# Norms of two layers made unit by unit, a first block swept one layer at a time, row tails behind two tallies, two late blocks instead of three

## The chip, the cores and the metric

One core of a Trainium2 chip runs the whole program. The metric is the device time of one execution in microseconds, as the median of several runs. A profiled execution of the same kernel is slower by a few microseconds, so its own time stands beside its span below.

## What is computed

Four graph layers over 4096 nodes with 64 features share one dense 4096 x 4096 float32 matrix `adj` (64 MiB). Each layer takes `h = relu(layernorm(x))` and adds something to `x`:

```
h0: x += 1 - 0.1*h0 - 0.01*sum(h0 * (adj @ h0))       # layer 0
h1: x += (adj @ h1) @ weight                            # layer 1
h2: x += adj @ (h2 @ W) + b                             # layer 2
h3: x += d_edge*edge_output + d_node*node_output        # layer 3: two GRU cells on masked sums of adj
```

Layer 3 uses `(adj > 0) @ h3`, and needs how many entries of each row are above zero; a sign count over the whole matrix decides whether a second path for negative entries runs (it does not with these inputs). In the row layout that the kernel uses, the row sum of layer 0 and the constant 1 shift every feature of a row alike, and a layernorm takes them out again. So the norms of layers 0 and 1 both come from `x` and `h0` alone, before any product with `adj`, and the products of layers 0 and 1 can share one pass over the matrix.

## The kernel before, in words

`adj` is cut into 8 blocks of 512 rows (its columns in the transposed matmul), and each block into 4 units of 2 MiB (8 chunks of 128 x 512). The matrix is streamed three times through a ring of 6 slots: pass 0 for layers 0 and 1, pass 1 for layer 2, pass 2 for layer 3. The last six units of a pass stay in the ring for the next pass, so 26 units are loaded in each of passes 1 and 2. All loads are issued by SP in a fixed order (L251 to L266); each waits until the unit that lay in its slot before has been used by TensorE (`used`), counted by VectorE (`tallied`) and by ScalarE (`signed`).

- TensorE sweeps a unit with 8 matmuls. `sweep` (L338) uses 64 columns of rows, and the even and odd chunks go to two halves of the array's columns. `wide_sweep` (L347) uses 128 columns, two layers at once.
- Pass 0 before: `first_units` (L355) sweeps units 0 to 5 with layer 0's rows as they land (L369), then the same six with layer 1's rows (L375). Blocks 0 and 1 keep their layers in separate banks. Blocks 2 and 5 (`PUT_OFF`) take layer 1 alone in pass 0; their layer 0 is done in pass 1 by a wide sweep. The other blocks are swept wide.
- At a block's end ScalarE copies the sums out (`save`, L616), TensorE multiplies them by a small weight (`tail12`, L301, issued after the first unit of the next block), and VectorE adds them to `x`, makes the norm of the next layer and its rows (`tail1`, L835 in pass 0, `tail2`, L849 in pass 1).
- Norms of layers 0 and 1: VectorE makes statistics (`group_squares`, L758), ScalarE the root (L595), VectorE the scale (`group_scales`, L773), ScalarE the rows, one ACTIVATE for each of 32 tiles (`group_rows`, L598). Before, layer 0 goes first in five groups of tiles, then layer 1 in four, and `h0_ready` and `h1_ready` count groups.
- Tallies: VectorE counts the positive entries of each unit (`tally_unit`, L798, two operations of 4 chunks each, L809 and L811), and folds them at a block's end (L815 to L819). Blocks in `LATE` are counted in pass 1 instead. ScalarE sums signs of every unit in pass 0 (`signs`, L606, two ACTIVATEs, L613).
- ScalarE's and VectorE's queues run in written order. Before, ScalarE does `save`, then `signs`, then the root for the block's tail at a block's first unit (L716 to L722), and VectorE does `tail1(b-1)` ahead of block b's first tally (L1092 to L1098). In pass 1 VectorE does `tail2(i)` and then the late tallies (L1102 to L1105).

Of the kernel before, what the change touches and what calls it, by code (L numbers as in the profile page):

```python
# [11 lines left out]
ALU = mybir.AluOpType  # L12
# [13 lines left out]
UC = 8  # L26
NSLOT = 6
GROUPS = ((0, 2), (2, 8), (8, 16), (16, 24), (24, 32))
# [8 lines left out]
LATE = (5, 4, 3)  # L37
PUT_OFF = (5, 2)

FIRST_SWEEP = (0, 1, 2, 3, 4, 5)  # L40
SECOND_SWEEP = (0, 4, 1, 5, 2, 3)
# [42 lines left out]
def gnn_stack(nc, x, at, weights, biases, out):  # L84
# [13 lines left out]
    turn = {n: k for k, n in enumerate(SECOND_SWEEP)}  # L98
# [6 lines left out]
    with ExitStack() as ctx:  # L105
# [3 lines left out]
        def sem(name):  # L109
# [18 lines left out]
                          for k in range(4))  # L128
# [19 lines left out]

        spans = (*GROUPS, *((u * UC, (u + 1) * UC) for u in range(UN)))
        NORMS = len(spans)  # L150
        halves, group_st = (work[:, lo:lo + NORMS * LG * k].rearrange("p (n t k) -> p n t k", n=NORMS, k=k)
                            for lo, k in ((0, 6), (NORMS * LG * 6, 7)))
# [90 lines left out]
        def _(sp):  # L243
# [7 lines left out]
            for i, (n, slot, before) in enumerate(loads):  # L251
# [48 lines left out]
        def _(pe):  # L300
            def tail12(p, i):  # L301
# [5 lines left out]
                for it in range(IT):  # L307
                    cols = slice(it * P, (it + 1) * P)
                    both, first, second = (PS[:, TAIL, it * P + lo:it * P + hi] for lo, hi in ((0, 2 * D), (0, D), (D, 2 * D)))
                    if p == 0 and b < 2:  # L310
# [44 lines left out]
            def first_units():  # L355
                n_part = UC // FIRST_PARTS
                for n in FIRST_SWEEP:
                    _, b, u, slot = uses[n]
                    if n > 0:
                        wait_unit(pe, n)  # L360
                    for q in range(UC):
                        c = u * UC + q
                        if n == 0 and q % n_part == 0:
                            pe.wait_ge(part_loaded[q // n_part], 16)
                        for g, (lo, _) in enumerate(GROUPS):
                            if b == 0 and lo == c:
                                pe.wait_ge(h0_ready, g + 1)
                        half = slice(D * (q % 2), D * (q % 2) + D)
                        pe.matmul(PS[half, 2 * b, :], H0[:, c, :], ring[:, slot, q, :],  # L369
                                  start=u == 0 and q < 2, stop=u == UN - 1 and q >= UC - 2)  # L370
                for n in SECOND_SWEEP:
                    _, b, u, slot = uses[n]
                    if b == 0:
                        pe.wait_ge(h1_ready, u + 1)
                    sweep(2 * b + 1, H1, n, u == 0, u == UN - 1).then_inc(used, 1)  # L375

            def pass0():
                first_units()
                for n in range(len(FIRST_SWEEP), PER):
                    _, b, u, _ = uses[n]  # L380
                    wait_unit(pe, n)
                    if b >= 4 and u == 0:
# [9 lines left out]
                    if b == 1 and u == 2:  # L392
                        weight_products()
                        tail12(0, 0)
                    if b > 1 and u == 0:
                        tail12(0, b - 1)

            def pass1():
                for k in range(PER):
# [22 lines left out]
                    if i > 0 and j == 0:  # L422
                        tail12(1, i - 1)
                    if i == 6 and j == 0:
                        sum_counts()
                    if i == 7 and j == 0:
# [159 lines left out]
        def _(act):  # L586
# [5 lines left out]
            def group_deviations(n):  # L592
                act.wait_ge(var_ready, n + 1)
                k = spans[n][1] - spans[n][0]
                nc.scalar.activation(group_st[:, n, 0:k, 4], group_st[:, n, 0:k, 3], ACT.Sqrt, bias=eps_sb[:],  # L595
                                     scale=1.0 / D).then_inc(std_ready, 1)

            def group_rows(n):  # L598
                act.wait_ge(scale_ready, n + 1)
                lo, hi = spans[n]  # L600
                for t in range(lo, hi):
                    ins = nc.scalar.activation((H0, H1)[n >= len(GROUPS)][:, t, :], X[:, t, :], ACT.Relu,  # L602
                                               bias=group_st[:, n, t - lo, 6:7], scale=group_st[:, n, t - lo, 5:6])
# [566 lines left out]
```

## Time and profile before

| | us |
|---|---|
| median of 3 runs | 624.91 (624.55 to 626.8) |
| the profiled execution | 628.74 |
| its span | 626.6 |
| pass 0, to the first matmul of pass 1 (L416) | 242.67 |
| pass 1, to the first matmul of pass 2 (L471) | 153.76 |
| pass 2 | 230.17 |

The span runs from the first to the last instruction; 2.1 us of the profiled time lie around it. The stage bounds are starts of matmuls in the timeline. Mean granted TensorE clock: 0.98.

### The profile page before, as it was taken

How to read it: one execution, taken by the hardware profiler on the slowest of the kernel's cores; microseconds unless marked ns; L12 is line 12 of the kernel's file. 1: busy time of each engine (PE TensorE's matmuls, PEld its weight loads, DVE VectorE, ACT ScalarE, POOL GpSimd, SP SyncE). 2: the span in 40 equal slices, each digit the busy share in tenths (PEclk: the TensorE clock that was granted, in tenths of full speed). 3: DMA queues.
4: the chain of work that ended last, by engine and by line, in shares of the span. 5: the costliest groups of instructions: out<-in, count | busy, mean ns of one | idle time of the engine just before them, and what ended most of it. 6: DMA issues, size and time to landing. Idle time of an engine off the chain costs nothing.

```text
span 626.6 us, 6605 instructions
## 1 busy us (share of the span) xinstructions
PE 583.4 (93%) x2362; PEld 258.6 (41%) x2362; DVE 381.3 (61%) x753; ACT 221.5 (35%) x335; POOL 20.1 (3%) x46
## 2 busy tenths in 40 slices
PE   4689969799999999999999997999999999999993
PEld 1123433344434444344334432345455454555551
DVE  5892198922025879339898742545675848557573
ACT  5893394766689662000000000012231312213132
POOL 0000000000000000000000000001010102010100
PEclk9899989799999999999999999999999999999997
DMA  8947658899898601999978998287887979797000
GB/s 330 428 200 280 256 218 319 324 424 426 315 354 322 249 0 39 429 430 430 404 271 303 391 427 366 67 339 282 324 323 295 330 287 353 291 344 300 8 9 8
DMA packets 13524, 180.06 MB, mean 287 GB/s; under 512 B 1584, under 2 KB 1712, under 8 KB 2736
## 3 DMA queue, kind: packets, MB, share of 16 engines
q1 hardware_dynamic: 13104, 178.55, 72.9%
q0 software_dynamic: 384, 1.05, 0.4%
q8 instruction: 20, 0.33, 0.2%
q14 instruction: 16, 0.13, 0.1%
HBM read 178.54 MB, written 1.05 MB: 287 GB/s over the span
## 4 chain that ended last, share of the span: by engine, by line
PE 77%; DMA 10%; DVE 7%; ACT 3%; SPq 1%; issue 1%; DVEq 0%; ACTq 0%; POOL 0%
PE PS L351 26%; PE PS L471 18%; DMA ring<-in_at 10%; PE PS L484 10%; PE PS L416 7%; PE PS L343 7%; DVE tally L811 4%; PE PS L453 2%; PE PS L447 2%; ACT pos L613 2%; PE PS L459 2%; PE PS L314 1%; PE PS L316 1%; PE PS L438 1%; PE PS L369 1%
## 5 line engine op out<-in xcount | busy, mean ns | idle before, releaser
L351 PE MATMUL PS<-ring,H_buf 128*128 128x512 f32 x384 | 169.7, 601 | 0.1
L811 DVE SCALAR_TENSOR_TENSOR tally<-ring,tally 128x2048 bf16<-128x2048 f32 x56 | 128.4, 2292 | 4.9 <-issue 0.4
L613 ACT ACTIVATE pos<-ring 128x2048 fp32r<-128x2048 f32 x64 | 122.3, 1911 | 5.1
L471 PE MATMUL PS<-ring,H_buf 128*64 128x512 f32 x512 | 116.9, 598 | 1.4 <-issue 1.4
L351 PEld LDWEIGHTS PS<-ring,H_buf 128*128 128x128 f32 x384 | 73.2, 193 | 92.1 <-issue 91.1
L912 DVE TENSOR_SCALAR pos<-ring 128x1024 fp32r<-128x1024 f32 x128 | 81.3, 692 | 33.4 <-PE PS L484 28.5
L416 PE MATMUL PS<-ring,H_buf 128*64 128x512 f32 x384 | 85.0, 595 | 3.3 <-DMA ring<-in_at 3.2
L484 PE MATMUL PS<-pos,H3HL 128*128 128x512 f32 x256 | 67.9, 407 | 0.0
L343 PE MATMUL PS<-ring,H_buf 128*64 128x512 f32 x288 | 64.0, 602 | 0.0
L471 PEld LDWEIGHTS PS<-ring,H_buf 128*64 128x64 f32 x512 | 34.0, 136 | 67.7 <-issue 67.6
L484 PEld LDWEIGHTS PS<-pos,H3HL 128*128 128x128 f32 x256 | 45.8, 188 | 21.6 <-issue 11.5
L839 DVE TENSOR_TENSOR X<-X,PS 128x256 f32<-128x256 f32 x8 | 3.3, 418 | 79.3 <-PE PS L316 43.0
L589 ACT ACTIVATE st<-st,eps_sb 128x4 f32<-128x4 f32 x16 | 4.8, 297 | 129.5 <-DVE st L749 129.5
L416 PEld LDWEIGHTS PS<-ring,H_buf 128*64 128x64 f32 x384 | 26.5, 137 | 56.6 <-issue 50.0
L369 PE MATMUL PS<-ring,H_buf 128*64 128x512 f32 x96 | 26.7, 704 | 17.5 <-ACT H_buf L602 8.8
L343 PEld LDWEIGHTS PS<-ring,H_buf 128*64 128x64 f32 x288 | 20.6, 139 | 40.8 <-issue 40.5
L622 ACT COPY saved<-PS 128x512 f32<-128x512 f32 x14 | 8.1, 582 | 76.7 <-PE PS L416 40.5
L282 POOL TENSOR_SCALAR_AFFINE_SELECT ring<-ring 128x128 f32<-128x128 f32 x32 | 13.2, 446 | 529.3 <-PE PS L416 378.9
L855 DVE TENSOR_TENSOR X<-X,PS 128x256 f32<-128x256 f32 x8 | 3.4, 421 | 40.8 <-PE PS L314 33.5
L602 ACT ACTIVATE H_buf<-X,work 128x64 f32<-128x64 f32 x64 | 22.1, 427 | 2.7 <-DVE work L777 2.6
L369 PEld LDWEIGHTS PS<-ring,H_buf 128*64 128x64 f32 x96 | 7.4, 158 | 36.0 <-issue 22.7
L650 ACT ACTIVATE T<-PS,pr 128x192 f32<-128x192 f32 x32 | 10.9, 422 | 25.6 <-DVE pr L936 24.0
(127 smaller groups left out, 367.5 us busy)
## 6 DMA issues: line engine op xcount, KB each, us to landing
ring<-in_at SPq DMA_DIRECT2D x83, 2048.0 KB, 8.9
ring<-in_at SPq DMA_DIRECT2D x4, 512.0 KB, 7.9
W<-in_weights SPq DMA_DIRECT2D x1, 1076.0 KB, 14.8
out<-X POOLq DMA_DIRECT2D x8, 128.0 KB, 4.6
X<-in_x SPq DMA_DIRECT2D x1, 768.0 KB, 6.6
X<-in_x SPq DMA_DIRECT2D x1, 256.0 KB, 3.2
T<-in_biases SPq DMA_DIRECT2D x1, 225.0 KB, 15.9
```

What stands on the lines that cost most here:

```text
L282: ins = nc.gpsimd.affine_select(out=A, in_=A, compare_op=ALU.not_equal, fill=0.0, base=0, pattern=[[-1, P]], channel_multiplier=1)
L343: ins = pe.matmul(PS[half, bank, :], rows[:, u * UC + q, :], ring[:, slot, q, :], start=first and q < 2, stop=last and q >= UC - 2)
L351: ins = pe.matmul(PS[:, bank, :], H_buf[:, u * UC + q, (0, D)[k - 1]:(2 * D, 3 * D)[k - 1]], ring[:, slot, q, :], start=first and q == 0, ...
L369: pe.matmul(PS[half, 2 * b, :], H0[:, c, :], ring[:, slot, q, :], start=u == 0 and q < 2, stop=u == UN - 1 and q >= UC - 2)
L416: ins = pe.matmul(PS[half, 4 + i % 2, :], H2[:, c, :], ring[:, slot, q, :], start=j == 0 and q < 2, stop=j == UN - 1 and q >= UC - 2)
L447: pe.matmul(G4[:, it, 0:HID], hT[half, it // 2, :], whid_sb[half, :], start=False, stop=False, skip_group_check=True)
L471: ins = pe.matmul(PS[half, ACC_A, :], H3[:, u * UC + q, :], ring[:, slot, q, :], start=j == 0 and q < 2, stop=j == UN - 1 and q >= UC - 2)
L484: ins = pe.matmul(PS[:, ACC_P, :], H3HL[:, u * UC + q, :], pos[:, (k * UC + q) % POS, :], start=j == 0 and q == 0, stop=j == UN - 1 and q ...
L602: ins = nc.scalar.activation((H0, H1)[n >= len(GROUPS)][:, t, :], X[:, t, :], ACT.Relu, bias=group_st[:, n, t - lo, 6:7], scale=group_st[: ...
L613: nc.scalar.activation(pos[:, 0:4, :], ring[:, uses[n][3], h * 4:h * 4 + 4, :], ACT.Sign, accum_out=sgn_col[:, 2 * n + h:2 * n + h + 1]).t ...
L811: ins = dve.scalar_tensor_tensor(tally4[:], A, 0.0, tally4[:], ALU.is_gt, ALU.add)
L912: dve.tensor_scalar(pos[:, at_:at_ + 2, :], ring[:, slot, q:q + 2, :], 0.0, None, ALU.is_gt).then_inc(masked, 1)
```

## The change

The five groups of layer 0's norms and the four of layer 1's become eight groups of one unit each, in the order `NORMS`, and layer 1's of a unit follows soon behind its layer 0's. Rows are counted tile by tile: each of the 64 ACTIVATEs increments `h0_ready` or `h1_ready`, and each matmul of block 0 waits for its own tile's count. Block 0 alone is swept one layer at a time, in the order `SWEEPS`, and block 1 becomes a wide block (its `tail12` too). The order in which slots are given back becomes that of the units. In pass 0 `tail1(b-1)` moves behind the tallies of block b's first two units, and ScalarE's root for it behind the signs of the second. `LATE` loses block 3, so its four tallies move from pass 1 to pass 0; the late tallies come three behind each `tail2` instead of four, and the summing of the counts comes one block earlier in pass 1.

```diff
-GROUPS = ((0, 2), (2, 8), (8, 16), (16, 24), (24, 32))
+NORMS = ((0, 0), (0, 1), (1, 0), (0, 2), (1, 1), (0, 3), (1, 2), (1, 3))
-LATE = (5, 4, 3)
+LATE = (5, 4)
-FIRST_SWEEP = (0, 1, 2, 3, 4, 5)
-SECOND_SWEEP = (0, 4, 1, 5, 2, 3)
+SWEEPS = ((0, 0), (0, 1), (1, 0), (1, 1), (0, 2), (1, 2), (0, 3), (1, 3))
...
-                        sp.wait_ge(used, turn.get(before, before) + 1)
+                        sp.wait_ge(used, before + 1)
...
-            def first_units():
+            def first_block():
...
+                for layer, u in SWEEPS:
+                    slot = uses[u][3]
+                    if u > 0:
+                        wait_unit(pe, u)
                     for q in range(UC):
                         c = u * UC + q
+                        if u == 0 and q % n_part == 0:
                             pe.wait_ge(part_loaded[q // n_part], 16)
+                        pe.wait_ge((h0_ready, h1_ready)[layer], c + 1)
                         half = slice(D * (q % 2), D * (q % 2) + D)
+                        ins = pe.matmul(PS[half, layer, :], (H0, H1)[layer][:, c, :], ring[:, slot, q, :],
+                                        start=u == 0 and q < 2, stop=u == UN - 1 and q >= UC - 2)
+                    if layer == 1:
+                        ins.then_inc(used, 1)
...
-                    if b == 1:
-                        sweep(2, H0, n, False, u == UN - 1)
-                        ins = sweep(3, H1, n, False, u == UN - 1)
-                    elif b in PUT_OFF:
+                    if b in PUT_OFF:
                         ins = sweep(4 + b % 2, H1, n, u == 0, u == UN - 1)
...
-                    if b == 1 and u == 2:
+                    if n == UN:
                         weight_products()
-                        tail12(0, 0)
-                    if b > 1 and u == 0:
+                    if u == 0:
                         tail12(0, b - 1)
...
+                for q in range(UC):
+                    nc.scalar.activation((H0, H1)[layer][:, u * UC + q, :], X[:, u * UC + q, :], ACT.Relu,
+                                         bias=group_st[:, n, q, 6:7], scale=group_st[:, n, q, 5:6])\
+                        .then_inc((h0_ready, h1_ready)[layer], 1)
...
+            for first in (0, 1, 2, 4, 6, 7):
+                both = range(first, first + 2 if first in (2, 4) else first + 1)
+                for n in both:
+                    group_deviations(n)
+                for n in both:
+                    group_rows(n)
...
-                if b > 0 and u == 0:
+                if b > 0 and u == 1:
                     deviations(norms_before(0, b - 1), IT)
...
+            for first in (0, 1, 2, 4, 6, 7):
+                both = range(first, first + 2 if first in (2, 4) else first + 1)
+                for n in both:
+                    group_squares(n)
+                for n in both:
+                    group_scales(n)
             for n in range(PER):
                 b, u = divmod(n, UN)
-                if b > 0 and u == 0:
-                    tail1(b - 1)
                 if b not in LATE:
                     tally_unit(n)
-                if n == 5:
+                if b > 0 and u == 1:
+                    tail1(b - 1)
+                if n == UN + 1:
                     take_products()
...
-                for n in late[max(0, 4 * i - 3):max(0, 4 * i + 1)]:
+                for n in late[max(0, 3 * i - 2):max(0, 3 * i + 1)]:
                     tally_unit(n)
```

In the new `group_squares` a layer-1 norm first waits for its unit's eight rows of layer 0 and updates `X` with them (L791's operation); a layer-0 norm waits for its part of `x`.

## Rows read from the trace of the kernel before

**Rows 1.** Busy time by stage: stretch, length, engines (instructions), granted clock, DMA share, GB/s

```profile
0.00:43.70 43.70, 26.17 (x96) 7.42 (x98) 32.88 (x141) 33.53 (x82) 0.69 (x6) 0.96 0.85 343
43.70:118.90 75.20, 65.14 (x288) 26.59 (x285) 47.41 (x55) 45.12 (x50) 0.00 (x0) 0.94 0.68 260
118.90:242.67 123.77, 123.77 (x338) 54.44 (x337) 61.18 (x81) 82.19 (x89) 0.00 (x0) 0.98 0.71 283
242.67:396.43 153.76, 149.02 (x612) 59.24 (x611) 98.68 (x144) 7.54 (x17) 1.03 (x4) 1.00 0.87 355
```

**Rows 2.** Timeline of TensorE at the start: start, length, what [idle before, releaser]

```profile
17.85 5.35 PE L369 MATMUL PS<-ring,H_buf 128*64 128x512 f32 x16 [2.22 <-DMA ring<-in_at]
25.96 3.65 PE L369 MATMUL PS<-ring,H_buf 128*64 128x512 f32 x16 [2.76 <-DMA ring<-in_at]
```

**Rows 3.** Timeline of TensorE where a block's sums were late

```profile
90.95 0.69 PE L311 MATMUL PS<-W,saved 128*128 128x64 f32 x2 [6.09 <-ACT saved L620]
...
117.22 1.92 PE L314 MATMUL PS<-W,saved 128*128 128x64 f32 x8 [3.97 <-ACT saved L622]
```

**Rows 4.** Busy time by stretch, columns as in rows 1, behind the first late sums

```profile
90.90:96.50 5.60, 5.55 (x22) 4.20 (x24) 5.44 (x3) 4.01 (x4) 0.00 (x0) 0.50 0.98 369
```

**Rows 5.** Timeline of TensorE: three narrow units, four wide ones, one tail

```profile
175.30 10.52 PE L343 MATMUL PS<-ring,H_buf 128*64 128x512 f32 x48
...
193.56 27.68 PE L351 MATMUL PS<-ring,H_buf 128*128 128x512 f32 x64
221.09 1.05 PE L316 MATMUL PS<-W,saved 128*128 128x128 f32 x8
```

**Rows 6.** Timeline: one norm of eight tiles from statistics to rows, and L791

```profile
8.46 1.10 DVE L762 BATCH_NORM_STATS2 work<-X 128x6 f32<-128x64 f32 x8
...
10.58 0.29 ACT L595 ACTIVATE work<-work,eps_sb 128x8 f32<-128x8 f32 x1
...
11.39 2.76 ACT L602 ACTIVATE H_buf<-X,work 128x64 f32<-128x64 f32 x8 [0.52 <-DVE work L777]
...
18.24 0.69 DVE L791 SCALAR_TENSOR_TENSOR X<-H_buf,X 128x512 f32<-128x512 f32 x1
```

**Rows 7.** Timeline of VectorE: first tallies of blocks, later tallies, first steps of tails

```profile
80.32 1.23 DVE L809 TENSOR_SCALAR tally<-ring 128x2048 bf16<-128x2048 f32 x1
...
101.21 0.41 DVE L839 TENSOR_TENSOR X<-X,PS 128x256 f32<-128x256 f32 x1
...
107.07 1.23 DVE L809 TENSOR_SCALAR tally<-ring 128x2048 bf16<-128x2048 f32 x1
...
108.37 16.55 DVE L811 SCALAR_TENSOR_TENSOR tally<-ring,tally 128x2048 bf16<-128x2048 f32 x7
...
126.89 0.41 DVE L839 TENSOR_TENSOR X<-X,PS 128x256 f32<-128x256 f32 x1
```

**Rows 8.** Timeline of ScalarE: two signs in a row, and a save

```profile
37.82 1.91 ACT L613 ACTIVATE pos<-ring 128x2048 fp32r<-128x2048 f32 x1
...
39.90 1.91 ACT L613 ACTIVATE pos<-ring 128x2048 fp32r<-128x2048 f32 x1
...
116.60 0.57 ACT L622 COPY saved<-PS 128x512 f32<-128x512 f32 x1
```

**Rows 9.** Timeline of TensorE at the end of pass 1

```profile
386.50 3.65 PE L416 MATMUL PS<-ring,H_buf 128*64 128x512 f32 x16 [1.24 <-DMA ring<-in_at]
391.37 3.65 PE L416 MATMUL PS<-ring,H_buf 128*64 128x512 f32 x16 [1.22 <-DMA ring<-in_at]
...
396.43 1.94 PE L471 MATMUL PS<-ring,H_buf 128*64 128x512 f32 x8 [1.40 <-issue]
```

**Rows 10.** Page, DMA issues (KB, us to landing) and groups (busy, mean ns, idle before)

```profile
L484 PE MATMUL PS<-pos,H3HL 128*128 128x512 f32 x256 | 67.9, 407 | 0.0
...
L369 PEld LDWEIGHTS PS<-ring,H_buf 128*64 128x64 f32 x96 | 7.4, 158 | 36.0 <-issue 22.7
...
ring<-in_at SPq DMA_DIRECT2D x83, 2048.0 KB, 8.9
```

More of the change, by code:

```diff
@@ L147, in gnn_stack @@
         TH = work[:].rearrange("p (k t d) -> p k t d", k=2, t=IT)
[L149 to L152, printed above, removed]
+        halves, group_st = (work[:, lo:lo + len(NORMS) * UC * k].rearrange("p (n t k) -> p n t k", n=len(NORMS), k=k)
+                            for lo, k in ((0, 6), (len(NORMS) * UC * 6, 7)))
         st = sb("st", [P, 5, LG])
@@ L309, in tail12 @@
                     both, first, second = (PS[:, TAIL, it * P + lo:it * P + hi] for lo, hi in ((0, 2 * D), (0, D), (D, 2 * D)))
-                    if p == 0 and b < 2:
+                    if p == 0 and b == 0:
                         pe.matmul(first, saved[:, 0, cols], i2_sb, start=True, stop=True)
@@ L364, in first_units @@
                             pe.wait_ge(part_loaded[q // n_part], 16)
-                        for g, (lo, _) in enumerate(GROUPS):
-                            if b == 0 and lo == c:
-                                pe.wait_ge(h0_ready, g + 1)
+                        pe.wait_ge((h0_ready, h1_ready)[layer], c + 1)
                         half = slice(D * (q % 2), D * (q % 2) + D)
-                        pe.matmul(PS[half, 2 * b, :], H0[:, c, :], ring[:, slot, q, :],
-                                  start=u == 0 and q < 2, stop=u == UN - 1 and q >= UC - 2)
@@ L377, in pass0 @@
             def pass0():
-                first_units()
-                for n in range(len(FIRST_SWEEP), PER):
+                first_block()
+                for n in range(UN, PER):
                     _, b, u, _ = uses[n]
                     wait_unit(pe, n)
-                    if b >= 4 and u == 0:
+                    if b >= 3 and u == 0:
                         pe.wait_ge(acc_saved, b - 1)
-                    if b == 1:
-                        sweep(2, H0, n, False, u == UN - 1)
-                        ins = sweep(3, H1, n, False, u == UN - 1)
-                    elif b in PUT_OFF:
+                    if b in PUT_OFF:
@@ L423, in pass1 @@
                         tail12(1, i - 1)
+                    if i == 5 and j == 0:
+                        sum_counts()
                     if i == 6 and j == 0:
-                        sum_counts()
-                    if i == 7 and j == 0:
                         sum_below()
@@ L599, in group_rows @@
                 act.wait_ge(scale_ready, n + 1)
[L600 to L603, printed above, removed]
-                ins.then_inc((h0_ready, h1_ready)[n >= len(GROUPS)], 1)
+                layer, u = NORMS[n]
+                for q in range(UC):
+                    nc.scalar.activation((H0, H1)[layer][:, u * UC + q, :], X[:, u * UC + q, :], ACT.Relu,
+                                         bias=group_st[:, n, q, 6:7], scale=group_st[:, n, q, 5:6])\
+                        .then_inc((h0_ready, h1_ready)[layer], 1)
             def signs(n):
@@ L756, in norm_b, with group_squares @@
                                                 ALU.max, ALU.mult)
-            def group_squares(n, lo, hi):
-                k = hi - lo
-                for t in range(lo, hi):
-                    dve.bn_stats(halves[:, n, t - lo, :], X[:, t, :])
+            def group_squares(n):
+                layer, u = NORMS[n]
+                t = slice(u * UC, (u + 1) * UC)
+                if layer == 0:
+                    dve.wait_ge(x_loaded[0 if u == 0 else 1], 16)
+                else:
+                    dve.wait_ge(h0_ready, (u + 1) * UC)
+                    dve.scalar_tensor_tensor(X[:, t, :], H0[:, t, :], -B_CONST, X[:, t, :], ALU.mult, ALU.add)
+                    dve.drain()
+                for q in range(UC):
+                    dve.bn_stats(halves[:, n, q, :], X[:, u * UC + q, :])
                 dve.drain()
-                part, g = (lambda c: halves[:, n, 0:k, c]), (lambda c: group_st[:, n, 0:k, c])
+                part, g = (lambda c: halves[:, n, :, c]), (lambda c: group_st[:, n, :, c])
                 dve.tensor_tensor(g(1), part(1), part(4), ALU.subtract)
```

61 lines of the change are left out of this document (11 added, 50 removed).

## The prediction, made before the kernel ran

> **What bounds the kernel now.** I read the busy time by stage first [rows 1]: TensorE is busy for the whole of 118.9 to 242.67, for 149.0 of pass 1's 153.8 us, but for only 26.2 of the first 43.7 us and 65.1 of the next 75.2. So from 118.9 on only less matmul work, or work begun earlier, can move the end; the time that can be won lies before 118.9. The timeline of TensorE says what it waited for there. At the start each unit's landing: unit 2's sweep begins at 25.96, after 2.76 us of idling for its DMA [rows 2]. Later the save of a block's sums, twice: 6.09 and 3.97 us [rows 3]. Behind the first of these the clock stood at 0.50, the lower level of 1.2 GHz, for 5.6 us [rows 4]; behind 2.76 us it did not, since the next unit took 3.65 us, full rate [rows 2]. The timelines of VectorE and ScalarE then give the prices of what stands in front of a save [rows 6 to 8].
>
> **Prices.** A narrow unit is 10.52/3 = 3.5 us, a wide one 27.68/4 = 6.9, a tail on TensorE 1.05 [rows 5]. So block 1 wide costs what two narrow sweeps cost: that edit moves order, not work. A norm's statistics take 10.58 - 8.46 = 2.1 us, 0.7 more for layer 1, root and scale 11.39 - 10.58 = 0.8, eight rows 2.76 [rows 6]. A tally is 16.55/7 x 2 = 4.7 us (3.7 for a block's first), a block of four with its fold 126.89 - 107.07 = 19.8, block 1 with the weight products' six copies 101.21 - 80.32 = 20.9, a VectorE tail 107.07 - 101.21 = 5.9 [rows 7]. Half a unit of signs is 2.08, a save 0.6 [rows 8].
>
> **The start.** Handing rows over tile by tile lets unit 0 start earlier and not stop at the group's edge, but what comes next is unit 1, and that waits for its DMA until 17.85 [rows 2]; SP's first six loads are not changed. Gain there: nothing. From 17.85 I leave the 5.35 us of unit 1 as they are and end at 23.2. The gain is what follows: instead of waiting for units 2 to 5, TensorE has layer 1's sweeps to do. The rows come in time: statistics of norm (0,1) begin at 8.4, when x's rest is there, and end at 10.5; scales 11.4; (1,0) to 14.2, (0,2) to 16.3; layer 1's rows of unit 0 run from 16.8 to 19.5 on ScalarE, then 2.8 us for each of three more groups to 28.5 with two roots between, (1,2) from 29.4, (1,3) from 33.1 to 35.8. VectorE is free at 33.0. Each is at least 3 us ahead of its sweep. Six sweeps from 23.2 end at 44.2, unit 4 (wide) at 51.1.
>
> **Where the moved tails and signs bind.** ScalarE starts signs at 35.8: four units are 8 x 2.08 = 16.7, the doubled save 1.2, so block 0's sums stand at 53.7, and TensorE, through with unit 4 and the weight products, waits some 2 us. Tail 0 is eight products, 2 x 1.05 (estimate): 55.8. Units 5 to 7 end at 76.5, unit 8 80.0, tail 81.0, units 9 to 11 91.5, unit 12 98.4. There it wants block 2's sums. VectorE: 33.0 + 19.8 (block 0) + 8.4 (two tallies) = 61.2; the first tail, now behind these two, 67.1; rest of block 1, 20.9 - 8.4 = 12.5, 79.6; two tallies of block 2 88.0; the next tail's variance, about half of 5.9, 90.7. Behind that in ScalarE's queue stand the root 0.3, four half signs 8.3 and the save 0.6: 100.0. TensorE waits 1.6 us. Both waits are shorter than the 2.76 us after which the clock stayed up.
>
> After 100.0 nothing is late by the same sums. Block 3's save, the next: VectorE 94 + 11.4 (block 2's last two and fold) + 8.4 = 113.8, variance 116.5, ScalarE 125.1, save 125.7, wanted at 100.0 + 1.05 + 20.7 + 6.9 = 128.7. Blocks 4 and 5 have no tallies, and VectorE catches up. Loads wait on SP for tallies and signs; unit 6 is released by its slot's second half sign at 40.0 and lands 8.9 later [rows 10] at 48.9, wanted at 62.7; unit 12, behind unit 6's tally at 72, at 81, wanted at 91.5. The tails are not wanted by pass 1 before it starts. So pass 1 starts at 100.0 + 1.05 (tail 2) + 20.7 (units 13 to 15) + 27.6 + 14 + 27.6 + 27.6 (blocks 4 to 7) + 4.2 (four tails) = 222.8, against 242.67 [rows 1]: **19.9 us earlier**.
>
> **Pass 1.** Before, its last units come 391.37 - 386.50 = 4.9 us apart, the DMA's pace, not 3.5 [rows 9]. Four tallies fewer should help, but three per tail leave block 4's first behind `tail2(2)`, where before it stood ahead. From pass 1's start: eight narrow and four wide units with three tails end block 5 at 58.8, first unit of block 4 and tail 63.3; VectorE's tail (with row sums 6.3) 69.6, three tallies 82.7, a tail 4.5, the last tally 91.9; the load behind it lands 8.9 later at 100.8; ten more at 4.9 give 149.8; last unit 3.5 and 1.4 of issue [rows 9] 154.7. Before 153.8 [rows 1]: 0.9 longer. From below TensorE alone needs 24 x 3.5 + 8 x 6.9 + 8 x 1.05 = 147.6, so -6. I take +0.9, the chain that is written in the queues. `sum_counts` a block earlier has the last fold 5 us before it. Pass 2 is not touched: 230.2.
>
> **What no row shows.** The 64 increments on ScalarE: before, eight rows take 2.76 with one increment. Bound below: nothing; above: 0.17 each, what a half sign's period has over its ACTIVATE (2.08 - 1.91) [rows 8], 11 us of ScalarE's start, of which about 7 come through behind the waits at 51 and 98. I take nothing, as no pause stands between rows. The Trainium skill speaks against many increments (TensorE: Matmul & The Clock Gate, section The cost: per-tile semaphore tail): increments on completion serialize, 26.3 ns each on TensorE; for 64 that would be an estimated 1.7 us and the result some 1 us later. No run here shows it. The 64 waits in front of block 0's matmuls: the mask products wait before every second matmul and still take 67.9/256 = 0.27 us each [rows 10]; I take nothing, the upper end is a rival.
>
> **Sum.** 628.74 profiled - 19.9 + 0.9 = 609.7; the median lies 3.8 below the profiled run, so 624.9 - 19.0 = **605.9 us**.
>
> **Rivals.** (a) *The old wait comes back at one block's end.* The saves are 2 to 3 us from binding, and tails now wait behind tallies that wait for loads. One gap like that of 90.95, 6.1 instead of 1.6, plus half of 5.6 us at the lower clock: +7.3, 613. For it: two 2 us waits are already forecast. Against: the tallies' durations hardly vary. (b) *Pass 1 becomes TensorE's alone:* the tallies no longer gate the ring, -6 to -7 from the forecast, 599. For it: four tallies less; against: the chain above. (c) *Slower:* the wait on every matmul keeps the odd chunk's half from starting beside the even one's and its weights from loading ahead. Then a matmul of block 0 costs 0.43 more (a narrow unit's 3.5/8 doubled) and two weight loads of 0.16 [rows 10], 0.75 on 56 matmuls: +42, less 3.6 that the two waits take up: 644. It decides from (19.0 + 3.6)/56 = 0.40 us per matmul. Against: the mask products. (d) *The change doesn't do what it says:* tile-by-tile rows gain nothing by themselves; that is in the forecast, and costs it nothing, since the gain is from the order of sweeps. Were pass 0 to become DMA-bound, 32 loads at 4.9 are 157 us, far from 222.
>
> **How the numbers follow.** Forecast (601 to 610) 0.68, (a) 0.14, (b) 0.10, (c) 0.05, a smaller loss of pairing or a tie 0.03. The range takes in (b) at 599, the increments' upper end (605.9 + 7) and (a): 598.5 to 613. Leaving out (c), the tie and a worse (a), it holds over 8 in 10. A measurement of this kernel tells about 0.5% from no change. Faster by over 0.5%: forecast, (b) and nearly all of (a), 0.90; within 0.5%: 0.04; slower: (c) and a part of the rest, 0.06.
>
> **What would show it.** In the profile after: the second sweep at about 17.9 with a DMA wait before it, then no TensorE idling to 51; two waits for a save of about 2 us near 51 and 98 with the clock at full level behind them; the first matmul of pass 1 near 223, of pass 2 near 377, then 230 us as before. Wrong would be: narrow units in block 0 over 3.7 us, rows over 0.345 us apart, a save waited for by over 3 us, or a clock at 0.5 after 25 us.

## The result: 2.6% faster, and where the time went

The median of the changed kernel is 609.26 us (608.36 to 610.89), 0.974 of the kernel before (95% interval 0.971 to 0.977; 625.68 in four runs beside it). The profiled execution took 608.69 us, its span 606.6. The stages of after, in the columns of [rows 1] (stretch, length, engines with their instructions, granted clock, DMA share, GB/s), cut at the end of block 0's eight sweeps, behind the tail behind block 2 (118.90 in before), at the first matmul of pass 1 and at the first of pass 2. The first cut has no counterpart, since 43.70 in [rows 1] is about the end of layer 0's six sweeps:

```profile
0.00:42.57 42.57, 32.59 (x129) 11.00 (x129) 30.02 (x133) 33.01 (x81) 0.70 (x6) 0.96 0.94 373
42.57:100.07 57.50, 55.36 (x182) 24.17 (x181) 52.93 (x57) 43.91 (x48) 0.00 (x0) 0.97 0.90 355
100.07:221.22 121.15, 121.15 (x338) 53.45 (x338) 81.78 (x95) 82.49 (x89) 0.00 (x0) 1.00 0.68 275
221.22:376.38 155.16, 150.22 (x611) 59.68 (x611) 74.73 (x128) 7.65 (x17) 1.03 (x4) 0.99 0.85 352
376.38:606.60 230.22, 219.30 (x1036) 110.86 (x1036) 141.51 (x335) 53.14 (x99) 19.80 (x36) 0.99 0.65 242
```

Pass 0 ends 21.45 us earlier (242.67 to 221.22), pass 1 is 1.4 longer (153.76 to 155.16), pass 2 the same (230.17 to 230.22). Of the 21.45 us 18.83 lie ahead of the end of that tail (118.90 to 100.07) and 2.62 behind it, where TensorE never idles in either kernel: there before still has the lower clock behind its second wait for a save, and its four wide units take 30.27 us, in after 27.68 (timelines of TensorE, before first):

```profile
118.93 30.27 PE L351 MATMUL PS<-ring,H_buf 128*128 128x512 f32 x64
```

```profile
100.07 27.68 PE L348 MATMUL PS<-ring,H_buf 128*128 128x512 f32 x64
```

Over the whole of pass 0 TensorE stands idle for 12.1 us where it was 27.6: 7.6 less in the first stretch, 7.9 less in the second. The other 6.0 of the 21.45 are busy time, for sweeps whose prices at full clock are the same; they go with the clock, which was 0.96, 0.94 and 0.98 in [rows 1] and is 0.96, 0.97 and 1.00.

The timeline of TensorE up to that tail (start, length, what, [idle before, releaser]):

```profile
7.51 6.71 PE L365 MATMUL PS<-ring,H_buf 128*64 128x512 f32 x16 [7.51 <-ACT H_buf L590]
16.69 25.95 PE L365 MATMUL PS<-ring,H_buf 128*64 128x512 f32 x112 [2.46 <-DMA ring<-in_at]
42.57 7.13 PE L348 MATMUL PS<-ring,H_buf 128*128 128x512 f32 x16
52.23 0.43 PE L308 MATMUL PS<-W,saved 128*128 128x64 f32 x2 [1.79 <-ACT saved L607]
54.07 22.52 PE L348 MATMUL PS<-ring,H_buf 128*128 128x512 f32 x48
...
91.64 7.13 PE L348 MATMUL PS<-ring,H_buf 128*128 128x512 f32 x16
99.13 1.10 PE L311 MATMUL PS<-W,saved 128*128 128x64 f32 x8 [0.35 <-ACT saved L609]
```

The second sweep still waits for unit 1's DMA; then seven sweeps of block 0 run from 16.69 to 42.6 without a stop (in the trace each fp32 matmul is two instructions, so x112 is 56 matmuls). Of the waits of 6.09 and 3.97 us [rows 3] there are left 1.79 and 0.35.

VectorE's queue shows why the saves come earlier. In before its first row tail waits 23.73 us for the products of block 0's sums, which TensorE begins at 72.4, and the later tallies, roots and so saves stand behind that tail. In after these products begin at 52.2, before the tail's turn, and VectorE has no such wait (timelines of VectorE, before and after):

```profile
74.45 0.42 DVE L839 TENSOR_TENSOR X<-X,PS 128x256 f32<-128x256 f32 x1 [23.73 <-PE PS L312]
```

```profile
60.56 0.41 DVE L813 TENSOR_TENSOR X<-X,PS 128x256 f32<-128x256 f32 x1
```

Pass 1 has one longer wait for a load, and pass 2 begins as before behind a short one:

```profile
299.41 7.09 PE L405 MATMUL PS<-ring,H_buf 128*64 128x512 f32 x32
310.35 5.35 PE L405 MATMUL PS<-ring,H_buf 128*64 128x512 f32 x16 [3.85 <-DMA ring<-in_at]
...
376.38 1.94 PE L460 MATMUL PS<-ring,H_buf 128*64 128x512 f32 x8 [1.09 <-issue]
```

The granted clock where units 5 to 7 run, in the columns of [rows 1], stood near its lower level of 1.2 GHz for some microseconds (0.57, then 0.86, in means of 3 us):

```profile
54.00:57.00 3.00, 3.00 (x7) 1.33 (x6) 2.91 (x2) 2.84 (x5) 0.00 (x0) 0.57 1.01 429
57.00:60.00 3.00, 3.00 (x7) 1.29 (x6) 2.93 (x2) 2.92 (x3) 0.00 (x0) 0.86 1.01 431
```

### The profile page after: what moved, and what is told of

It is laid out like the page before. It is cut to its first block, busy times and chain, and to the rows that moved or that the text cites. A ratio compares the mean times of both kernels' runs of the same rounds, so it can differ in the third digit from the quotient of the medians.

```text
span 606.6 us, 6457 instructions
## 1 busy us (share of the span) xinstructions
PE 578.6 (95%) x2290; PEld 259.2 (43%) x2290; DVE 381.0 (63%) x746; ACT 220.2 (36%) x332; POOL 21.5 (4%) x46
## 4 chain that ended last, share of the span: by engine, by line
PE 77%; DVE 13%; ACT 4%; DMA 3%; issue 1%; DVEq 1%; SPq 0%; POOL 0%; ACTq 0%
PE PS L348 26%; PE PS L460 19%; PE PS L405 11%; PE PS L473 11%; DVE tally L785 8%; PE PS L340 2%; ACT H_buf L590 2%; PE PS L442 2%; PE PS L436 2%; DMA ring<-in_at 2%; PE PS L448 2%; ACT pos L601 1%; PE PS L311 1%; PE PS L313 1%; DMA X<-in_x 1%
## 5 line engine op out<-in xcount | busy, mean ns | idle before, releaser
L348 PE MATMUL PS<-ring,H_buf 128*128 128x512 f32 x448 | 196.8, 598 | 0.0
L348 PEld LDWEIGHTS PS<-ring,H_buf 128*128 128x128 f32 x448 | 84.8, 191 | 106.6 <-issue 105.8
L460 PE MATMUL PS<-ring,H_buf 128*64 128x512 f32 x512 | 116.9, 598 | 1.1 <-issue 1.1
L405 PE MATMUL PS<-ring,H_buf 128*64 128x512 f32 x384 | 86.3, 605 | 3.9 <-DMA ring<-in_at 3.9
L460 PEld LDWEIGHTS PS<-ring,H_buf 128*64 128x64 f32 x512 | 34.0, 136 | 67.4 <-issue 67.3
L405 PEld LDWEIGHTS PS<-ring,H_buf 128*64 128x64 f32 x384 | 27.0, 139 | 58.0 <-issue 51.5
L365 PE MATMUL PS<-ring,H_buf 128*64 128x512 f32 x128 | 32.7, 672 | 10.0 <-ACT H_buf L590 7.5
L279 POOL TENSOR_SCALAR_AFFINE_SELECT ring<-ring 128x128 f32<-128x128 f32 x32 | 14.6, 491 | 507.4 <-PE PS L405 362.3
L340 PE MATMUL PS<-ring,H_buf 128*64 128x512 f32 x128 | 28.3, 595 | 0.0
L365 PEld LDWEIGHTS PS<-ring,H_buf 128*64 128x64 f32 x128 | 11.0, 152 | 30.8 <-issue 23.1
L891 DVE TENSOR_SCALAR V<-PS 128x8 f32<-128x8 f32 x8 | 1.3, 167 | 27.9 <-PE PS L442 27.9
```

The source lines that it names most:

```text
L279: ins = nc.gpsimd.affine_select(out=A, in_=A, compare_op=ALU.not_equal, fill=0.0, base=0, pattern=[[-1, P]], channel_multiplier=1)
L340: ins = pe.matmul(PS[half, bank, :], rows[:, u * UC + q, :], ring[:, slot, q, :], start=first and q < 2, stop=last and q >= UC - 2)
L348: ins = pe.matmul(PS[:, bank, :], H_buf[:, u * UC + q, (0, D)[k - 1]:(2 * D, 3 * D)[k - 1]], ring[:, slot, q, :], start=first and q == 0, ...
L365: ins = pe.matmul(PS[half, layer, :], (H0, H1)[layer][:, c, :], ring[:, slot, q, :], start=u == 0 and q < 2, stop=u == UN - 1 and q >= UC - 2)
L405: ins = pe.matmul(PS[half, 4 + i % 2, :], H2[:, c, :], ring[:, slot, q, :], start=j == 0 and q < 2, stop=j == UN - 1 and q >= UC - 2)
L460: ins = pe.matmul(PS[half, ACC_A, :], H3[:, u * UC + q, :], ring[:, slot, q, :], start=j == 0 and q < 2, stop=j == UN - 1 and q >= UC - 2)
```

## The experiments

Stage lengths below are read from the timeline of TensorE as in the table of before: pass 0 to the first matmul of pass 1, pass 1 to the first of pass 2. Ratios are to the kernel before, run on the same chip beside each kernel, so they compare kernels better than medians from different chips do.

### Is the profiled execution slower than the median?

The kernel before, unchanged.

> The kernel before, unchanged, profiled once more, to size the step from the profiled execution to the median. If the 3.8 us by which the profiled execution stood above the median were one execution's own, its profiled time lies within 624.5 to 627 this time; if the profile adds them always, it stands at 628 to 629 again.

Measured: median 626.81 (625.09 to 628.2, ten runs), ratio 0.9996 (0.9977 to 1.0016), profiled execution 626.89. The profiled execution lies at the median; that of before (628.74) was long by itself. In the repeat pass 0 took 240.44 instead of 242.67, pass 1 154.16, pass 2 230.17. So the 3.8 us that the prediction took off between profile and median aren't a property of profiling, and the statement at the head of this document that a profiled execution is slower by a few microseconds doesn't hold. The repeat's second wait for a save was 3.27 us where [rows 3] has 3.97.

### The change again

> The changed kernel, unchanged, on the same chip as the repaired ones, and profiled again. Theory (whether the clock falls behind the wait of 1.8 us near 50 differs between executions, and the wait near 99 takes it up): the first matmul of pass 1 within 1 us of 221.2 with the clock up or down near 55, pass 1 at 154 to 156, median 608 to 610. Rival: the clock's fall belongs to the kernel, and stands at the same place again.

Measured: median 609.58 (608.19 to 610.64), ratio 0.9735 (0.9713 to 0.9757); pass 0 221.30, pass 1 154.62. The two waits repeat, and so does the fall of the clock behind the first, at the same place, as the rival had it (timeline of TensorE, then the stretch behind it in the columns of [rows 1]):

```profile
52.29 0.43 PE L308 MATMUL PS<-W,saved 128*128 128x64 f32 x2 [1.90 <-ACT saved L607]
...
99.21 1.10 PE L311 MATMUL PS<-W,saved 128*128 128x64 f32 x8 [0.39 <-ACT saved L609]
```

```profile
54.00:57.00 3.00, 3.00 (x7) 1.45 (x7) 2.91 (x2) 2.84 (x5) 0.00 (x0) 0.50 0.99 418
```

Pass 1's wait for loads was spread over three units this time (1.27, 1.75 and 1.48 us, and 0.24 near the end), 4.7 in all against 3.85.

### Rows handed over by unit instead of by tile

```diff
-                        pe.wait_ge((h0_ready, h1_ready)[layer], c + 1)
+                        if q == 0:
+                            pe.wait_ge((h0_ready, h1_ready)[layer], u + 1)
...
-                        .then_inc((h0_ready, h1_ready)[layer], 1)
+                ins.then_inc((h0_ready, h1_ready)[layer], 1)
...
-                    dve.wait_ge(h0_ready, (u + 1) * UC)
+                    dve.wait_ge(h0_ready, u + 1)
```

> The changed kernel with rows handed over by units of eight tiles instead of tile by tile: one increment and one wait per unit and layer. Theory (the second sweep waits for its DMA in any case, and a later wait for a save takes up the rest): the first sweep starts 2 us later, the second at 16.7 as before, and the time is within 1 us of 609. Rival (the hand-over by tile is worth its own start): 2 us or more are lost, 611 or over; and if the 64 increments and waits cost anything, the sweeps get shorter.

Measured: median 609.59 (608.84 to 612.05), ratio 0.9735 (0.9698 to 0.9771); pass 0 221.55. Unit 0 starts later, at 9.81 instead of 7.51, and the second sweep waits again for the same load:

```profile
9.81 5.12 PE L366 MATMUL PS<-ring,H_buf 128*64 128x512 f32 x16 [9.81 <-ACT H_buf L591]
16.96 7.09 PE L366 MATMUL PS<-ring,H_buf 128*64 128x512 f32 x32 [2.03 <-DMA ring<-in_at]
25.42 17.39 PE L366 MATMUL PS<-ring,H_buf 128*64 128x512 f32 x80 [1.38 <-ACT H_buf L591]
```

The groups of costliest instructions (busy, mean ns of one, idle before) have the 64 rows, of after first, then of this kernel, whose rows are a line lower:

```profile
L590 ACT ACTIVATE H_buf<-X,work 128x64 f32<-128x64 f32 x64 | 21.9, 426 | 2.5 <-DVE work L769 2.4
```

```profile
L591 ACT ACTIVATE H_buf<-X,work 128x64 f32<-128x64 f32 x64 | 21.9, 427 | 2.5 <-DVE work L770 2.4
```

So 64 increments against 8 cost nothing on ScalarE, and 64 waits against 8 nothing on TensorE that reaches the end: block 0, whose fourth sweep waits 1.38 us for its rows in this kernel, ends at 42.8, in after at 42.6. These two ends hide a difference: by units TensorE loses 1.38 us to rows, by tiles after lost about as much to a low clock at the start (see the last section), and in both the first save is waited for until 52. So the tile-by-tile hand-over by itself is worth nothing at the end here; a run by tiles with the clock up all through was not seen. The Trainium skill (TensorE: Matmul & The Clock Gate, The cost: per-tile semaphore tail) has increments on completion serialize at 26.3 ns each on TensorE; on ScalarE's rows these runs show no such cost (426 against 427 ns).

### The weights' loads later

```diff
-                if i == 2:
+                if i == 4:
                     sp.dma_start(W[:], weights).then_inc(w_loaded, 16)
                     sp.dma_start(bias_more, biases).then_inc(w_loaded, 16)
```

> The changed kernel with the weights and biases loaded behind unit 3 instead of behind unit 1, so that unit 1 lands earlier. Theory: the second sweep starts at about 14.3 instead of 16.7, but block 0's save is bound by ScalarE's queue, so the wait for it near 50 grows by as much, and the time stays within 1 us of 609. Rival (the start counts in full): 2.4 us less, 606.9.

Measured: median 611.33 (610.31 to 613.62), ratio 0.9761 (0.9723 to 0.9799); pass 0 223.10. The second sweep began at 17.05, behind 3.82 us of idling for the same DMA, not earlier than after's 16.69. Unit 1 landed 4.9 us behind the last part of unit 0 (12.11 to 17.01), as it does in after (11.74 to 16.64): the weights issued behind it don't set its time. The premise fell, and 611.33 is neither of the two times forecast; how much of an earlier start would reach the end stays open. The 1.8 us by which pass 0 was longer than in the repeat of the change go with a wait of 2.07 us at 97.3 and a clock of 0.62 to 0.67 behind it, where after has 0.35 us there.

### The tails' old place, in the kernel before and in the changed one

The first kernel is before with `tail1` behind the tallies of a block's first two units and the root behind their signs, nothing else moved. (`take_products` goes to the fourth unit of block 1, behind that block's `tail1`.) The second is after with both put back to the block's first unit.

```diff
-                if b > 0 and u == 0:
+                if b > 0 and u == 1:
                     deviations(norms_before(0, b - 1), IT)
...
-                if b > 0 and u == 0:
-                    tail1(b - 1)
                 if b not in LATE:
                     tally_unit(n)
-                if n == 5:
+                if b > 0 and u == 1:
+                    tail1(b - 1)
+                if n == 7:
```

> The kernel before with one part of the change alone: row tails of pass 0 behind the tallies of two units, ScalarE's root behind the second unit's signs. Theory (this part gives little without the new order of sweeps): the wait for a save at 85 shrinks from 6.1 to about 2 us, the one at 113 stays, pass 1 begins 3 to 5 us earlier than 242.7, and the time is 620 to 622. Rival (the tails' place is what the change lives on): both waits go, and the time is 612 or less.

Measured: median 623.04 (622.79 to 623.83), ratio 0.994 (0.9913 to 0.9967), some 3.5 us faster than before, a little less than expected. Pass 0 took 237.97 against 240.44 in the repeat of before. The first wait shrank from 6.09 to 1.92, the second grew to 5.05:

```profile
86.26 0.43 PE L311 MATMUL PS<-W,saved 128*128 128x64 f32 x2 [1.92 <-ACT saved L620]
...
112.52 1.91 PE L314 MATMUL PS<-W,saved 128*128 128x64 f32 x8 [5.05 <-ACT saved L622]
```

So in the order of before the tails' move took 4.2 us off the first wait and gave 1.8 (against the repeat's 3.27) back at the second: it turned part of the one into the other. Two tallies now fill a part of VectorE's wait for the products of block 0's sums, which is 15.09 us in this kernel where it was 23.73. By itself the move is a small part of the whole gain of some 16 us; the rest goes with the order of the sweeps and norms, which the runs have only together.

> The changed kernel with the row tails of pass 0 and ScalarE's root for them back at the first unit of the next block. Theory (the gain is from the order of the sweeps): the first matmul of pass 1 stays within 1.5 us of 221.2, and the time within 608 to 611. Rival (the tails' new place removed the two waits for a save): waits of 4 to 6 us with a low clock behind them come back near 85 to 120, and the time is 617 or over.

Measured: median 606.95 (606.44 to 608.34), ratio 0.9679 (0.9648 to 0.971), 2.3 to 2.6 us faster than after and its repeat, and below the 608 to 611 that were expected (the intervals of the ratios touch at 0.971). Pass 0 took 219.11. The tail behind block 2 comes without any wait, two microseconds earlier than in after:

```profile
97.02 1.10 PE L311 MATMUL PS<-W,saved 128*128 128x64 f32 x8
```

and the clock stayed up behind the first wait, which was 1.61 us (columns of [rows 1]):

```profile
54.00:57.00 3.00, 3.00 (x10) 1.45 (x9) 2.28 (x6) 2.31 (x5) 0.00 (x0) 1.00 1.02 429
```

In the changed kernel the tails' new place costs something. With the tails behind two tallies, block 2's sums are saved at 99.1 whatever TensorE does before: either the clock falls behind the first wait, three wide units take 22.5 us, and 0.35 to 0.39 us of waiting are left (after, its repeat and the rows by unit), or it stays up, and TensorE waits 2.05 to 2.07 (four tallies behind a tail, three late blocks, the weights later). With the tails first that save ends two microseconds earlier and nothing is late there, so a clock that stays up counts. In this one profiled execution the 2 us are the clock that stayed up, 1.7, and the wait, 0.35; that the four runs of this kernel (606.44 to 608.34) lie below the four of after (608.36 to 610.89) and barely meet those of its repeat (608.19 to 610.64) says that it is more than one execution's luck.

### Three late blocks again, four tallies behind each tail

```diff
-LATE = (5, 4)
+LATE = (5, 4, 3)
...
-                for n in late[max(0, 3 * i - 2):max(0, 3 * i + 1)]:
+                for n in late[max(0, 4 * i - 3):max(0, 4 * i + 1)]:
                     tally_unit(n)
-                if i == 4:
+                if i == 5:
                     count_below()
...
```

(`sum_counts`, `sum_below` and `take_below` a block later too.)

> The changed kernel with block 3 late again, and with the late tallies four behind each tail and the counts summed one block later, as before. Theory (the ring in pass 1 is gated by where block 4's first tally stands, not by the number of late tallies): pass 0 is unchanged at 221 to 222, pass 1 is some 3 us shorter than the 155.2 of the changed kernel, and the time is near 606. Rival (fewer late blocks shorten pass 1): four more tallies there lengthen it by 4 us or more, and the time is 613 or over.

Measured: median 607.73 (606.99 to 609.51), ratio 0.9697 (0.9666 to 0.9727); pass 0 221.22, pass 1 153.46. Pass 0 takes to the hundredth what it takes in after, though not by the same way: the first wait was 0.62 us, the clock stayed up, and the second was 2.07, with the clock up behind it too (timeline of TensorE, then columns of [rows 1]):

```profile
99.13 1.10 PE L311 MATMUL PS<-W,saved 128*128 128x64 f32 x8 [2.07 <-ACT saved L609]
```

```profile
101.00:104.00 3.00, 3.00 (x9) 1.33 (x8) 2.74 (x4) 2.84 (x5) 0.00 (x0) 1.00 1.01 431
```

So block 3's tallies can lie in either pass for pass 0's sake. Pass 1 is 1.7 us shorter than in after, with four tallies more in it. But this edit does two things: it adds the tallies, and by four behind a tail it puts block 4's first ahead of `tail2(2)`. The next kernel has the second without the first.

### Four late tallies behind a tail, two late blocks

```diff
-                for n in late[max(0, 3 * i - 2):max(0, 3 * i + 1)]:
+                for n in late[max(0, 4 * i - 3):max(0, 4 * i + 1)]:
                     tally_unit(n)
```

> The changed kernel, two late blocks, but four late tallies behind each tail instead of three, so that block 4's first tally stands ahead of the third tail of pass 1. Theory: the 3.85 us wait for DMA at 306.5 and the low clock behind it vanish, pass 1 takes 148 to 151 us, and the time is 604 to 605. Rival (pass 1 goes at the pace of the DMA or of VectorE's whole work): the waits move to other units of pass 1 and the time stays at 609.

Measured: median 604.63 (602.59 to 606.0), ratio 0.9627 (0.9595 to 0.9659); pass 1 149.21, 6 us shorter than in after and 4.3 shorter than with three late blocks (which sums the counts a block later, too), where the last units wait for loads as they did in before [rows 9] (timeline of TensorE with three late blocks):

```profile
364.79 3.65 PE L405 MATMUL PS<-ring,H_buf 128*64 128x512 f32 x16 [1.24 <-DMA ring<-in_at]
370.17 3.65 PE L405 MATMUL PS<-ring,H_buf 128*64 128x512 f32 x16 [1.73 <-DMA ring<-in_at]
```

So both count: four fewer late tallies do shorten pass 1 (the medians, 604.63 and 607.73, are 3.1 us apart), but only if the rest don't stand behind a tail that waits. With three behind each tail the change gave that gain away. The timeline of VectorE in after shows what stood in the way. Behind block 5's fold it idles for 4.44 us, since `tail2(2)` waits for its weight product (L313), and block 4's first tally is written behind it, though its unit is in the ring (TensorE sweeps it from 279.82):

```profile
279.54 0.69 DVE L793 TENSOR_REDUCE pos_col<-tally 128x1 f32<-128x512 bf16 x1
284.67 0.42 DVE L829 TENSOR_TENSOR X<-X,PS 128x256 f32<-128x256 f32 x1 [4.44 <-PE PS L313]
...
291.08 1.23 DVE L783 TENSOR_SCALAR tally<-ring 128x2048 bf16<-128x2048 f32 x1
```

With four behind each tail that tally stands ahead of `tail2(2)`. The idling is 0.76, block 4's remaining six half tallies run behind the tail, and in place of 3.85 us TensorE waits 0.82, one unit later. Of the 6 us 3.0 are this wait, 1.7 the lower clock behind it (5.35 us for a unit of 3.65) and 1.1 the short wait at the pass's end. The edit also moves block 4's last tally ahead of `tail2(3)`; what that does by itself no run shows (timelines of VectorE and TensorE of this kernel):

```profile
284.88 2.29 DVE L785 SCALAR_TENSOR_TENSOR tally<-ring,tally 128x2048 bf16<-128x2048 f32 x1
287.94 0.42 DVE L829 TENSOR_TENSOR X<-X,PS 128x256 f32<-128x256 f32 x1 [0.76 <-PE PS L313]
...
314.02 7.13 PE L348 MATMUL PS<-ring,H_buf 128*128 128x512 f32 x16 [0.82 <-DMA ring<-in_at]
```

The median gained less than the 6 us of pass 1, and in the profiled execution pass 0 was longer, 224.49. There the clock stayed up behind the first wait (1.64 us) and fell behind the second (2.05), just where four wide units follow (columns of [rows 1]):

```profile
54.00:57.00 3.00, 3.00 (x9) 1.38 (x9) 2.91 (x2) 2.84 (x5) 0.00 (x0) 1.00 1.01 429
...
99.00:101.00 2.00, 1.96 (x9) 1.96 (x10) 1.93 (x2) 1.93 (x2) 0.00 (x0) 0.52 0.60 213
101.00:104.00 3.00, 3.00 (x5) 1.26 (x5) 2.74 (x4) 2.84 (x4) 0.00 (x0) 0.50 1.02 437
```

From this tail to pass 1 it took 125.4 us (99.05 to 224.49), in after 122.1 (99.13 to 221.22). So a fall of the clock costs some 3 us there, where no later wait takes it up (1.7 with the weights later, where it was shorter).

### A block's save ahead of its last unit's signs

```diff
-                if b > 0 and u == 0:
-                    save(0, b - 1)
+                if u == UN - 1:
+                    save(0, b)
                 signs(n)
...
-            save(0, NB - 1)
```

> The changed kernel with each save of pass 0 ahead of the signs of its block's last unit in ScalarE's queue instead of behind them. Theory (the saves are late only because signs stand in front of them): the waits of 1.8 us near 50 and 0.35 near 99 and the low clock behind the first go, the first matmul of pass 1 comes 3 to 4 us before 221.2, and the time is 605 to 606. Rival (signs behind the saves give slots back later): waits for DMA take their place, 609 or over.

Measured: median 605.87 (605.38 to 606.79), ratio 0.9666 (0.9635 to 0.9697); pass 0 218.34, 2.9 shorter than after's. Neither save is waited for any more. The timelines of ScalarE, of after and then of this kernel, show block 0's save, behind the eight and behind the six half signs:

```profile
49.28 1.91 ACT L601 ACTIVATE pos<-ring 128x2048 fp32r<-128x2048 f32 x1
...
51.19 0.99 ACT L607 COPY saved<-PS 128x1024 f32<-128x1024 f32 x1
```

```profile
46.94 0.99 ACT L607 COPY saved<-PS 128x1024 f32<-128x1024 f32 x1
48.01 1.91 ACT L601 ACTIVATE pos<-ring 128x2048 fp32r<-128x2048 f32 x1
```

Block 0's sums are complete at 42.6, but after writes their copy behind signs of the block's units, which the copy doesn't need. With that order changed, both waits are gone. Pass 0 gained 2.9 although its start was slow: block 0 ended at 43.9 for after's 42.6.

### The two repairs together, and with the tails first

The edits of the last two together; then also the tails back at a block's first unit.

> The changed kernel with both repairs: saves ahead of the last signs of a block in pass 0, and four late tallies behind each tail in pass 1. Theory (the two waits are apart and their gains add up: 2.9 us in pass 0, 5.9 us in pass 1): first matmul of pass 1 at 218.3, pass 1 of 149 us, a span near 597.6 and a time near 600. Rival (an earlier pass 1 meets loads that are no earlier): the waits for DMA come back and the time is 604 or over.

Measured: median 599.48 (598.46 to 600.02), ratio 0.957 (0.9551 to 0.9589); pass 0 217.19, pass 1 148.94.

> The same with the row tails of pass 0 back at the first unit of a block. Theory (the tails' new place makes block 2's save late, and the early saves have already taken that away): within 1 us of the kernel with both repairs, near 599 to 600. Rival (tails behind two tallies help once the saves are early): 602 or over.

Measured: median 597.76 (595.92 to 598.73), ratio 0.9542 (0.952 to 0.9565); pass 0 217.08, pass 1 148.34. From the start of the second sweep to the end of pass 1 TensorE stands still nowhere; its busy time fills both stretches (columns of [rows 1]):

```profile
16.70:100.00 83.30, 83.27 (x302) 33.92 (x303) 71.81 (x124) 70.67 (x107) 0.00 (x0) 0.98 0.89 356
...
215.56:365.00 149.44, 149.44 (x614) 59.81 (x612) 80.54 (x133) 10.98 (x20) 1.03 (x4) 1.00 0.88 366
```

Beside the repeat of the change on the same chip the two repairs give 10.1 us together (599.48 for 609.58). In ratios to before they take 0.0165 off the 0.9735 of the change; alone they took 0.0108 and 0.0069, so they add up within the noise. Once the saves are early, the tails' place moves pass 0 by 0.1 us, and the intervals of the two ratios overlap: whether the 1.7 us between the medians are left of its cost isn't settled. The fastest kernel of the study is 4.6% below before.

## Why the prediction was right, and which terms were off

**The direction and the mechanism.** The waits for the loads of units 2 to 5 were filled with layer 1's sweeps, and both waits for a save shrank, as forecast: 7.6 and 7.9 us of idling less. The other 6.0 of pass 0's gain are a clock that stood lower for a shorter time. The prediction held that the time to be won lies before 118.9, since TensorE is busy from there on; 2.6 us of it lay behind, where TensorE was busy at the lower clock. Its sum had them all the same, since it priced the rest of pass 0 at full clock: 122.8 us from that tail on, where before took 125.5 and after 122.1. Pass 1 was to start at 222.8 and started at 221.22; pass 1 was to take 154.7 and took 155.16; pass 2 was right to 0.1. The profiled execution was to take 609.7 and took 608.69.

**The start.** It gained nothing through the hand-over, as said: the second sweep waits for unit 1, and with the rows by unit the time is the same. It began at 16.69 instead of 17.85, as unit 1 landed earlier (16.61 to 17.05 in the kernels of the change, 17.25 to 17.85 in those of before; why stays open); the seven sweeps took 25.95 where the working had 26.35. The norms ended 1.1 us earlier than worked out (first signs at 34.69 on ScalarE, forecast 35.8; first tally at 31.95 on VectorE, forecast 33.0).

**The two waits for a save.** Both are where they were put. The first was 1.79 for some 2; its save ended at 52.2 for 53.7. The second was 0.35 for 1.6; its save ended at 99.1 for 100.0. That the second was so short is no merit of the sum: its save came 0.9 earlier than forecast, and TensorE 0.4 later (98.8 for 98.4), since the low clock had used up its lead.

**The clock: a step that failed.** The prediction held that behind these waits the clock stays up, because it did behind 2.76 us [rows 2]. It fell behind 1.79 (0.57), and to 0.50 behind 1.90 in the repeat; a clock at 0.5 after 25 us was on the prediction's own list of what would be wrong. Units 5 to 7 took 22.52 us; at full level they take 20.82 in the fastest kernel. These 1.7 us cost nothing in after, since the second wait took them up. The other row of the same group spoke against the step and wasn't weighed: unit 1's 5.35 us behind 2.22 of idling is a unit in part at the lower clock (0.68 over its length). One row with a clock that stayed up is no bound.

**Pass 1.** The +0.9 (measured +1.4, or +1.0 against the repeat of before) had the cause that was named: block 4's first tally behind `tail2(2)`. Four behind a tail gives 5.4 to 6 us back (against the repeat and the first profile of the change); with it pass 1 is at 149.2, near the 147.6 that the prediction had for TensorE alone. That the sum came out so near is in part luck: it had the last ten loads 4.9 us apart hold TensorE up to the end of the pass, but after waits for one load, 3.85 us at 306.5, then loses 1.7 to the clock, and meets no other wait for a load that the profile shows.

**Profile and median: the term that was mis-sized.** 609.7 was turned into 605.9 by taking off 3.8, the distance of the one profiled execution of before from its median. The repeat of before has 626.89 profiled and 626.81 median, the change 608.69 and 609.26. The whole error of the median, +3.4, is this term (3.8 too much taken off, 0.6 by which the change's median lies above its profile) less the 1.0 by which the profile came out below its forecast.

**The rivals.** (a) No old wait came back; a profile with a wait of 2 us and the lower clock behind it cost 3 us, not 7. (b) Pass 1 was not TensorE's alone in after, but is within 1 to 2 us of it with four tallies behind a tail. (c) Waits ahead of every matmul don't break the pairing of halves: 56 matmuls in 25.95 us, 0.46 each with the start's low clock in it, where the rival needed some 1.2. (d) That tile-by-tile rows gain nothing by themselves is so.

**Not seen beforehand.** The tails' new place costs 2.3 to 2.6 us in the changed kernel, though it gains 3.5 in the kernel before. That three tallies per tail cost something was seen, but not that they give away what the drop of block 3 from the late blocks could bring: with four per tail that drop is worth 4.3 us of pass 1, and it costs pass 0 nothing. The prediction worked out a wait at each of the two places, but took the orders in ScalarE's and VectorE's queues as given and didn't ask what each stands behind.

**Open.** Why the clock falls in one execution and not in another behind the same wait (2.07 us with the weights later and with three late blocks); how much of an earlier second sweep would reach the end; what of the gain is the order of the sweeps and what the earlier norms of layer 1, since neither can be had without the other.

## What to carry to other kernels

When the bound engine waits for a copy or a count, read on the copying engine's timeline what is written ahead of it in its queue: two small moves in a queue's order were worth 10 us here, more than half of what the whole change brought. A part of a change can gain in the old kernel and cost in the new one, so take it back in the new one too. And the profiled execution is one run: its distance to the median isn't to be carried over to another kernel.

## What the runs showed of the hardware

- The granted clock fell from 1.00 to about 0.5 behind idling of TensorE as short as 1.79 us, but not always: behind the wait near 51 us it fell at 1.79, 1.90 and 1.95 (after, its repeat, rows by unit) and stayed at 1.00 at 0.62, 1.61 and 1.64 (three late blocks; tails first; four per tail). Behind the wait near 98 it fell at 2.05 and 2.07 (four per tail; weights later) and stayed up at 2.07 (three late blocks). At the start the first stretch of the second sweep had 0.53 behind 2.46 us in after, but 1.00 behind 2.03 with the rows by unit, where unit 0's sweep ran later and in 5.12 us instead of 6.71 (columns of [rows 1], after, then that kernel):

```profile
16.70:20.00 3.30, 3.30 (x9) 0.92 (x11) 3.00 (x22) 3.30 (x11) 0.00 (x0) 0.53 1.08 443
```

```profile
16.70:20.00 3.30, 3.04 (x14) 1.06 (x16) 3.00 (x20) 3.30 (x11) 0.00 (x0) 1.00 1.06 434
```

- What a fall costs depends on what follows: 1.7 us in three wide units, nothing at the end where a later wait takes it up, 1.7 and 3.3 (weights later; four per tail) where TensorE has no further wait in the pass.
- An increment on each of 64 ScalarE instructions, and a wait ahead of each of 64 matmuls, cost nothing that a row or a median shows, beside the run with 8 of each.
- Two smaller loads (1076 and 225 KB) issued right behind unit 1, or two units later, made no difference to unit 1's landing: 4.9 us behind the last part of unit 0 in both.
